# Denominator sums of three attention layers: some chunks given to accumulating DMAs, and the signs and joins of two convolutions shared out anew

## The chip, the cores and the metric

One Trainium2 chip, all 8 NeuronCores, each with one image of the batch of 8; there is no traffic between cores. The metric is device time in microseconds of the slowest core.

## The reference

Each image is 64 channels by 64x64 pixels (N = 4096 positions). Four layers follow each other; L numbers them 0 to 3, and the kernel's program treats layers 0, 1 and 3 as "attention" and layer 2 as "the middle".

```
L0: xq = fq(x); q,k,v = 1x1 convs to 32 channels (8-bit fake-quantised weights)
    z = softmax(q^T k) v ; out = fq(xq + conv1x1(fq(z), wp))
L1: q,k to 32 channels, v to 64; a = softmax(exp(-|q-k|^2 / (2 sigma^2))) ; out = x + reshape(a v)
L2: two rounds (w3, then w_pw) of
      s = sign(x + b11);  y = x + conv3x3(s, scale * sign(w)) ; y += b12 ; y = prelu(y, a1) ; y += b13
L3: q,k to 8 channels, v to 64 ; out = gamma * (softmax(q^T k) v) + x
```

A softmax needs, for each of the 4096 queries, the sum over all 4096 keys of the exponentials. The kernel forms exp(scores) with keys on the partitions, so this sum runs over the partitions and over 32 chunks of 128 keys.

## The kernel before

**Tiling.** Queries go in BLOCKS = 4 blocks of 1024, keys in CHUNKS = 32 chunks of 128: 128 steps for each attention layer, numbered g, with j = g // 32 the block and c = g % 32 the chunk. A step is one slot of a program that is laid out by hand: `TASKS[slot]`, `MAXIMA[slot]` and a few lags say what each engine does in which slot, and each engine runs its list in order and meets the others by semaphores.

**One step** in layers 0 and 3: TensorE computes the scores of 128 keys against 1024 queries into two PSUM banks (`score`, L995); ScalarE turns each half into exponentials (L833) in one of PBUF = 6 tiles `probs` (128x1024, float32); two slots later TensorE multiplies that tile with the values (`weigh`: L1020 in layer 0, L1044 in layers 1 and 3). In layer 1 ScalarE applies exp twice (L828, L808). Beside this, layers 0 and 3 find the row maxima of the next block: 64 matmuls (L1128) and 64 reductions on VectorE (L1197) for each block.

**The sums.** For each chunk somebody has to add its `probs` tile to the denominators. Three lists by layer and block say who:

- `TENSOR_CHUNKS`: TensorE multiplies the tile by ones (L1020 with `ones` in layer 0; `add_up`, L1057, in layers 1 and 3), one group of four column tiles.
- `VECTOR_CHUNKS`: VectorE adds the tile to `sum_v[j % 2]` (L1458).
- `POOL_CHUNKS`: all others; GpSimd adds the tile to `sum_p[j % 2]` (L663).

At the end of a block TensorE multiplies `sum_p` and `sum_v` by ones too (`weigh_quarters` for layer 0, `denominators` for the others). Before ScalarE writes into a `probs` tile again, six steps later, `free_probs` makes it wait until TensorE has weighed the tile and until whoever sums it has done so. GpSimd also does the fake quantisation between layer 0 and 1 (`quantise_weighted`, `quantise_end`), and small work on the maxima.

**The middle.** TensorE mixes the channels; VectorE adds the residual (`x2`, L1404) and takes signs: two `tensor_scalar` of 64 partitions (L1338), then a copy shifted by one row to the other 64 partitions (L1343), as each matmul of a convolution takes two rows of taps at once. `convolve` (L929) for block j waits for the signs of block j + 1. Then, in a ring between two engines for each of 8 tiles: VectorE scales and adds (`after_conv`, L1354), ScalarE takes the positive part (L761) and the negative part (L767), VectorE joins them (`join`, L1362), ScalarE adds the last bias (`lift`, L773).

Of the kernel before, what the change touches and what calls it, by code (L numbers as in the profile page):

```python
# [74 lines left out]
def chunks_where(taken):  # L75
# [3 lines left out]
TENSOR_CHUNKS = {0: [[2, 5, 8, 11, 14, 17, 20, 23, 25, 26, 30, 31]]  # L79
                 + [[3, 4, 7, 10, 11, 14, 17, 20, 23, 25, 27, 30, 31]] * (BLOCKS - 2)  # L80
                 + [[5, 7, 11, 13, 27, 30, 31]],
                 1: [chunks_where(lambda c: c >= 10 and c % 3 == 2 or c >= CHUNKS - 2)]
                 + [chunks_where(lambda c: c >= 10 and c % 3 == 1 or c >= CHUNKS - 2)] * (BLOCKS - 1),
                 3: [chunks_where(lambda c: c >= 9 and c % 2 or c == CHUNKS - 2)] * (BLOCKS - 1)
                 + [chunks_where(lambda c: c >= CHUNKS - 3)]}
# [3 lines left out]
                 3: [[]] * (BLOCKS - 1) + [chunks_where(lambda c: c % 2 and c < CHUNKS - 3)]}  # L89
POOL_CHUNKS = {L: [[c for c in range(CHUNKS) if c not in VECTOR_CHUNKS[L][j] and c not in TENSOR_CHUNKS[L][j]]  # L90
# [3 lines left out]
def vector_sums(L, j):  # L94

    return sum(max(len(chunks) - 1, 0) for chunks in VECTOR_CHUNKS[L][:j])

# [168 lines left out]
def lay_out_middle():  # L266
# [4 lines left out]
    for j in range(BLOCKS):  # L271
        lay(m + j, "mix", j, j)
        lay(m + j + 1, "sign", 0, j)
    for i in range(2):
        for j in range(BLOCKS):
            s = m + 3 + 5 * i + j
            lay(s, "conv", i, j, j)
            lay(s + 1, "join", i, j)
            lay(s + 2, "lift", i, j)
            if i == 0:  # L280
                lay(s + 3, "sign", 1, j)
    for slot, j, bank in ((12, 0, SPARE), (13, 1, SUMS), (14, 2, SPARE), (15, 3, SUMS)):
# [33 lines left out]
def program(nc, a_x, a_wall, a_fq, a_conv, a_convn, a_vec, a_cst, out):  # L316
    ctx = ExitStack()
    with ctx:
# [157 lines left out]
        pool_sum = sems("pool_sum")  # L476

# [32 lines left out]
        def low_places(L, j):  # L510
# [3 lines left out]
                    for t in range(2) for i, dst, row in ((0, q[L], 2 * D), (1, k[L], D))]  # L514

# [59 lines left out]
        def _(pool):  # L575
# [88 lines left out]

            for n in range(KEYS_STEP):
# [12 lines left out]
            for slot in range(SLOTS):  # L678
# [19 lines left out]
        def _(act):  # L698
# [39 lines left out]
            def task(kind, *of):  # L738
# [14 lines left out]
                elif kind == "join":  # L753
# [4 lines left out]
                    if n >= 4:  # L758

                        act.wait_ge(joined, n - 3)  # L760
                    act.activation(sim[:, n % 4, HALF:BLOCK], sim[:, n % 4, 0:HALF], ACT.Relu, bias=v((V_B12, V_B22)[i]))\  # L761
                        .then_inc(positive_ready, 1)
                    if n >= 2:
# [4 lines left out]
                        .then_inc(negative_ready, 1)  # L768
                elif kind == "lift":
# [19 lines left out]
            def free_probs(L, g):  # L789
# [9 lines left out]
                elif c in POOL_CHUNKS[user][j]:  # L799
# [48 lines left out]
        def _(pe):  # L848
# [155 lines left out]
            def weigh_quarters(j, c, p):  # L1004
# [6 lines left out]
                if last:  # L1011
# [49 lines left out]
            def denominators(L, j):  # L1061
# [117 lines left out]
        def _(dve):  # L1179
# [33 lines left out]
            def prepare():  # L1213
# [9 lines left out]
                for col, of in ((V_N11, V_B11), (V_N21, V_B21), (V_N12, V_B12), (V_N22, V_B22), (V_NA1, V_A1), (V_NA2, V_A2)):  # L1223
                    ts(v(col), v(of), -1.0, None, ALU.mult)
                step.do(tt(v(V_TMP), v(V_SIGMA), v(V_SIGMA), ALU.mult))
# [103 lines left out]
            def sign(i, j):  # L1329

                if i == 0:
                    dve.wait_ge(x2_ready, j + 1)
                src = (x2, xm)[i]
                if i == 1:
                    dve.wait_ge(xm_ready, j + 1)
                for t in range(2):
                    r0 = 1 + (2 * j + t) * ROWS
# [262 lines left out]
```

## Time and profile before

| | us |
|---|---|
| median of 3 timed runs | 922.2 |
| lowest and highest of them | 865.83 and 928.17 |
| the profiled execution | 866.27 |
| its span on the slowest core (core 5) | 864.5 |
| spans of the eight cores | 858.2 to 864.5 |
| mean granted TensorE clock, core 5 | 0.951 |

The span is the time from the first to the last instruction of a core; 1.8 us of the profiled execution lie around it. Busy shares of the span: TensorE matmuls 91%, GpSimd 70%, ScalarE 69%, VectorE 61%. The layers follow each other in time: layer 0 to 299 us, layer 1 to 543 us, the middle and the start of layer 3 to 633 us, layer 3 to the end.

### The profile page before, as it was taken

Reading aid. Unit: us, or ns where it says so; the run is one execution under the profiler, and the core shown is the slowest. Engines: PE = TensorE matmul, PEld = TensorE weight load, DVE = VectorE, ACT = ScalarE, POOL = GpSimd, SP = SyncE. Lnnn points to the kernel's source line nnn. Section 1 sums busy time; section 2 is a strip of 40 time slices with the busy share of each in tenths; the row PEclk is TensorE's granted clock in tenths of the full one; section 3 lists DMA queues with packets and bytes.
Section 4 is the critical chain, followed back from the end, with each engine's and each line's share of the span. In section 5 each row is a group of like instructions: output and inputs, shape, how many; then the busy total and the mean of one; then the engine's idle time right before and its main releaser. Section 6 shows DMA issues by size and latency. Waiting matters only on the chain.

```text
span 864.5 us, 13466 instructions; the slowest of 8 cores (858.2 to 864.5 us)
## 1 busy us (share of the span) xinstructions
PE 784.2 (91%) x5128; PEld 228.7 (26%) x5128; DVE 529.5 (61%) x755; ACT 599.0 (69%) x853; POOL 605.3 (70%) x355
## 2 busy tenths in 40 slices
PE   4789999999989979999999999866989999999997
PEld 1233333333333322222222211421222222222221
DVE  6767868768736656059230120576768788787397
ACT  1555666566677789999999999166646556656673
POOL 8605969969869966889899799100059588597595
PEclk8788999999999999999999999987569999999999
DMA  4100000000000000000000000000000000000000
GB/s 133 40 17 2 2 1 2 19 1 2 20 1 2 19 1 19 1 0 1 1 1 1 1 0 1 2 0 1 0 1 2 2 13 1 1 13 1 7 7 13
DMA packets 6113, 7.54 MB, mean 9 GB/s; under 512 B 1824, under 2 KB 4512, under 8 KB 6048
## 3 DMA queue, kind: packets, MB, share of 16 engines
q1 hardware_dynamic: 6048, 6.67, 2.8%
q8 instruction: 41, 0.67, 0.3%
q14 instruction: 24, 0.20, 0.1%
HBM read 2.86 MB, written 1.05 MB: 5 GB/s over the span
## 4 chain that ended last, share of the span: by engine, by line
PE 61%; DVE 12%; ACT 10%; issue 9%; POOL 7%; DMA 0%; ACTq 0%; DVEq 0%; SPq 0%; POOLq 0%
PE ps_o L1044 18%; PE ps_s L995 9%; PE ps_o L1020 9%; PE ps_m L1128 6%; POOL sum_p L663 5%; PE ps_d L1057 4%; DVE sum_v L1458 4%; ACT probs L808 4%; PE ps_s L1128 3%; ACT sim L828 2%; ACT probs L833 1%; PE ps_s L1104 1%; PE ps_s L1105 1%; PE ps_d L896 1%; DVE maxes L1197 1%
## 5 line engine op out<-in xcount | busy, mean ns | idle before, releaser
L663 POOL TENSOR_TENSOR sum_p<-sum_p,probs 128x1024 f32<-128x1024 f32 x199 | 490.6, 2466 | 49.5 <-ACT probs L833 26.4
L833 ACT ACTIVATE probs<-ps_s 128x512 f32<-128x512 f32 x512 | 276.5, 596 | 158.9 <-PE ps_s L995 139.9
L1044 PE MATMUL ps_o<-probs,values 128*64 128x512 f32 x1024 | 276.6, 619 | 13.9 <-ACT probs L808 9.6
L1197 DVE TENSOR_REDUCE maxes<-ps_m 128x1 f32<-128x512 f32 x252 | 167.6, 685 | 44.3 <-PE ps_m L1128 36.1
L995 PE MATMUL ps_s<-q,k 128*128 128x512 f16 x512 | 156.8, 387 | 3.8 <-ACT probs L833 2.9
L828 ACT ACTIVATE sim<-ps_s 128x1024 f32<-128x1024 f32 x128 | 130.0, 1093 | 6.7 <-PE ps_s L995 6.6
L808 ACT ACTIVATE probs<-sim 128x2048 f32<-128x2048 f32 x64 | 126.8, 1982 | 2.0 <-POOL sum_p L663 1.9
L1197 DVE TENSOR_REDUCE maxes<-ps_s 128x1 f32<-128x512 f32 x132 | 90.6, 686 | 33.7 <-PE ps_s L1128 23.4
L1128 PE MATMUL ps_m<-k,q 96*128 96x512 f16 (+1 forms) x252 | 87.5, 394 | 4.7 <-ACT q L818 3.0
L1020 PE MATMUL ps_o<-probs,values 128*32 128x256 f32 x1024 | 82.7, 394 | 1.8 <-ACT probs L833 1.5
L1458 DVE TENSOR_TENSOR sum_v<-sum_v,probs 128x1024 f32<-128x1024 f32 x32 | 72.7, 2272 | 15.9 <-ACT probs L808 8.7
L640 POOL TENSOR_SCALAR own<-own 128x8 f32<-128x8 f32 x8 | 1.6, 197 | 114.5 <-DVE own L1307 114.5
L572 DVE COPY unnorm<-ps_o 128x512 f32<-128x512 f32 x4 | 2.8, 692 | 127.6 <-PE ps_d L1057 83.5
L1044 PEld LDWEIGHTS ps_o<-probs,values 128*64 128x64 f32 x1024 | 51.2, 135 | 101.9 <-issue 60.2
L663 POOL TENSOR_TENSOR sum_p<-probs 128x1024 f32<-128x1024 f32 x12 | 29.3, 2440 | 62.4 <-ACT probs L833 47.2
L995 PEld LDWEIGHTS ps_s<-q,k 128*128 128x128 f16 x512 | 37.1, 98 | 119.4 <-issue 44.8
L995 PE MATMUL ps_s<-k,q 32*128 32x512 f16 x256 | 52.8, 390 | 1.6 <-ACT probs L833 1.6
L1128 PE MATMUL ps_s<-k,q 96*128 96x512 f16 (+1 forms) x132 | 51.9, 393 | 0.5 <-DVE maxes L1197 0.4
L1057 PE MATMUL ps_d<-probs,ones 128*32 128x256 f32 x624 | 49.4, 391 | 0.3 <-ACT probs L808 0.3
L1128 PEld LDWEIGHTS ps_m<-k,q 96*128 96x128 f16 (+1 forms) x252 | 21.0, 94 | 70.6 <-DVE maxes L1197 55.2
L1192 DVE CUSTOM_DVE_ANT_0 sim<-ps_s,sim 128x512 f32<-128x512 f32 x44 | 30.1, 691 | 11.9 <-ACT sim L787 10.4
L1020 PEld LDWEIGHTS ps_o<-probs,values 128*32 128x32 f32 x1024 | 20.4, 108 | 54.4 <-issue 41.2
(207 smaller groups left out, 699.7 us busy)
## 6 DMA issues: line engine op xcount, KB each, us to landing
xin<-in_x SPq DMA_DIRECT2D x4, 256.0 KB, 7.3
out<-x SPq DMA_DIRECT2D x4, 256.0 KB, 2.0
q<-high SPq DMA_DIRECT2D x28, 32.0 KB, 1.9
k<-high SPq DMA_DIRECT2D x28, 32.0 KB, 1.9
x<-in_convn SPq DMA_DIRECT2D x1, 576.0 KB, 9.2
q<-low SPq DMA_DIRECT2D x14, 32.0 KB, 1.9
k<-low SPq DMA_DIRECT2D x14, 32.0 KB, 1.9
wall<-in_wall SPq DMA_DIRECT2D x1, 416.0 KB, 6.5
```

The source lines that it names most:

```text
L663: tt(total[:, :], other, probs_of(L, g), ALU.add).then_inc(pool_sum[L], 1)
L808: act.activation(probs[:, to:to + 2, :], sim[:, at:at + 2, :], ACT.Exp).then_inc(probs_ready[1], 1)
L828: act.activation(sim[:, g % 4, :], s_tile(g), ACT.Exp).then_inc(sim_ready, 1)
L833: act.activation(probs_of(L, g)[:, bank(t)], landing(score_bank(L, g, t)), ACT.Exp)\
L995: mm = pe.matmul(ps_s[:, at, :], keys, queries, start=True, stop=True)
L1020: mm = pe.matmul(ps_o[D * a:D * (a + 1), col:col + width], left, right[:, a * width:(a + 1) * width], start=(c == 0 and n == 0), stop=(las ...
L1044: mm = pe.matmul(ps_o[half(t), :], values[L][:, c, :], probs_of(L, g)[:, bank(t)], start=(c == 0), stop=(c == CHUNKS - 1))
L1057: mm = pe.matmul(ps_d[D * a:D * (a + 1), 0:width], ones[:, 0:D], part[:, a * width:(a + 1) * width], start=start, stop=stop)
L1128: pe.matmul(landing(at), left, right, start=True, stop=True).then_inc(max_ready[L], 1)
L1192: dve.tensor_tensor_reduce(excess(i), landing(pair_banks(i)[0]), excess(i), 1.0, LEAST, ALU.add, ALU.max, maxes[:, at:at + 1]).then_inc(ma ...
L1197: dve.tensor_reduce(maxes[:, at:at + 1], landing(max_bank(L, i)), AX.X, ALU.max).then_inc(max_taken[L], 1)
L1458: tt(total, other, probs_of(L, g), ALU.add).then_inc(vector_sum[L], 1)
```

## The change

**Sums.** A fourth party is added: `QUEUE_CHUNKS`. For chunks of these lists GpSimd issues a DMA that copies the `probs` tile (first of its chain) to `sum_v[chain]` or adds it there (`accum_op=ALU.add`), 512 KB each. There are two chains, one for each `sum_v` tile. A chain's next DMA waits for its last one; it holds every fourth chunk.

| chunks by party | tensor | vector | pool | DMA chains |
|---|---|---|---|---|
| L0 block 0 | 12 -> 4 | 0 | 20 -> 15 | 0 -> 7 + 6 |
| L0 blocks 1, 2 | 13 -> 7 | 0 | 19 -> 12 | 0 -> 7 + 6 |
| L0 block 3 | 7 -> 3 | 15 | 10 -> 8 | 0 -> 6 |
| L1 | unchanged | unchanged | unchanged | 0 |
| L3 blocks 0 to 2 | 13 -> 4 | 0 | 19 -> 16 | 0 -> 6 + 6 |
| L3 block 3 | 3 | 14 -> 8 | 15 | 0 -> 6 |

The issue stands in GpSimd's list ahead of its own addition of the slot. `free_probs` waits for the DMA of a queue chunk. At a block's end TensorE multiplies each used `sum_v` by ones: two groups more in the first three blocks of layers 0 and 3, one more in their last.

**Convolutions.** Of the signs, VectorE keeps one half (partitions 0 to 63 of the source), GpSimd takes the other, and ScalarE makes the shifted copy (new task "below"). Of the join, the positive part (L761) is dropped: prelu(y) = y + (1 - a) * relu(-y), with `V_B12` added into `V_B13` and 1 - a in place of -a, so VectorE joins with the unclipped tile.

```
+CHAINS = 2
+QUEUE_START = {0: 3, 3: 5}
+def chained(L, j, chain):
+    if L == 1 or j == BLOCKS - 1 and chain:
+        return []
+    first = QUEUE_START[L] if j < BLOCKS - 1 else 7
+    return chunks_where(lambda c: first <= c < CHUNKS - 4 and c % (2 * CHAINS) == (3, 1)[chain])
-TENSOR_CHUNKS = {0: [[2, 5, 8, 11, 14, 17, 20, 23, 25, 26, 30, 31]]
-                 + [[3, 4, 7, 10, 11, 14, 17, 20, 23, 25, 27, 30, 31]] * (BLOCKS - 2)
-                 + [[5, 7, 11, 13, 27, 30, 31]],
+TENSOR_CHUNKS = {0: [[10, 20, 30, 31]] + [[4, 10, 12, 20, 29, 30, 31]] * (BLOCKS - 2) + [[5, 30, 31]],
-                 3: [chunks_where(lambda c: c >= 9 and c % 2 or c == CHUNKS - 2)] * (BLOCKS - 1)
-                 + [chunks_where(lambda c: c >= CHUNKS - 3)]}
+                 3: [[16, 29, 30, 31]] * (BLOCKS - 1) + [[29, 30, 31]]}
-                 3: [[]] * (BLOCKS - 1) + [chunks_where(lambda c: c % 2 and c < CHUNKS - 3)]}
+                 3: [[]] * (BLOCKS - 1) + [[1, 3, 5, 9, 13, 17, 21, 25]]}
...
+            def queue_part_of_sums(L, g):
+                j, c = g // CHUNKS, g % CHUNKS
+                for chain, chunks in enumerate(QUEUE_CHUNKS[L][j]):
+                    if c not in chunks:
+                        continue
+                    n = chunks.index(c)
+                    if n:
+                        pool.wait_ge(queue_sum[L][chain], queue_sums(L, j, chain) + 16 * n)
+                    elif block_before(L, j):
+                        pool.wait_ge(*sums_read(*block_before(L, j)))
+                    pool.wait_ge(*probs_done(L, g))
+                    total = sum_v[chain][:, :]
+                    if n == 0:
+                        pool.dma_start(total, probs_of(L, g)).then_inc(queue_sum[L][chain], 16)
+                    else:
+                        pool.dma_start(total, probs_of(L, g), accum_op=ALU.add).then_inc(queue_sum[L][chain], 16)
...
                     if before and before[0] == L:
+                        queue_part_of_sums(*before)
                         pool_part_of_sums(*before)
...
-                    act.activation(sim[:, n % 4, HALF:BLOCK], sim[:, n % 4, 0:HALF], ACT.Relu, bias=v((V_B12, V_B22)[i]))\
-                        .then_inc(positive_ready, 1)
...
+                elif kind == "below":
+                    i, j = of
+                    act.wait_ge(upper_signs[i], j + 1)
+                    act.wait_ge(lower_signs[i], j + 1)
+                    r0 = 2 * j * ROWS
+                    act_copy(padded[i][half(1), r0:r0 + 2 * ROWS, LEFT:LEFT + W],
+                             padded[i][half(0), r0 + 1:r0 + 1 + 2 * ROWS, LEFT:LEFT + W]).then_inc(sign_ready[i], 1)
...
+                for chain, chunks in enumerate(QUEUE_CHUNKS[user][j]):
+                    if c in chunks:
+                        act.wait_ge(queue_sum[user][chain], queue_sums(user, j, chain) + 16 * (chunks.index(c) + 1))
...
-                stt(part, part, v((V_NA1, V_NA2)[i]), sim[:, n % 4, HALF:BLOCK], ALU.mult, ALU.add).then_inc(joined, 1)
+                stt(part, part, v((V_NA1, V_NA2)[i]), sim[:, n % 4, 0:HALF], ALU.mult, ALU.add).then_inc(joined, 1)
```

## Rows read from the trace of the kernel before

**Rows 1.** Spans and granted clock by core: the slowest core.

```profile
core 5: 864.5 us, clock 0.951
```

**Rows 2.** Stretches: PE, PEld, DVE, ACT, POOL busy (instructions); clock, DMA share, GB/s.

```profile
126.80:189.20 62.40, 60.94 (x538) 22.10 (x536) 46.06 (x73) 38.08 (x71) 52.75 (x39) 1.00 0.03 8
...
249.20:298.60 49.40, 44.13 (x421) 15.19 (x424) 30.49 (x21) 38.48 (x75) 42.89 (x23) 1.00 0.04 10
...
542.80:600.20 57.40, 38.24 (x332) 18.66 (x332) 38.39 (x61) 23.72 (x35) 1.84 (x2) 0.88 0.00 1
600.20:633.10 32.90, 29.38 (x83) 7.12 (x83) 23.85 (x68) 18.78 (x33) 0.65 (x3) 0.54 0.00 0
...
691.00:748.40 57.40, 54.48 (x386) 12.96 (x388) 45.49 (x70) 35.24 (x66) 43.30 (x21) 1.00 0.02 6
...
804.50:864.00 59.50, 52.52 (x278) 12.62 (x276) 45.67 (x19) 35.18 (x66) 43.29 (x14) 1.00 0.03 10
```

**Rows 3.** The page's costliest group: busy us, mean ns, idle before.

```profile
L663 POOL TENSOR_TENSOR sum_p<-sum_p,probs 128x1024 f32<-128x1024 f32 x199 | 490.6, 2466 | 49.5 <-ACT probs L833 26.4
```

**Rows 4.** Timeline in layer 0: start, us, engine, line; TensorE, then ScalarE.

```profile
151.20 0.64 PE L1020 MATMUL ps_o<-probs,values 128*32 128x256 f32 x8
...
151.65 0.61 PE L1020 MATMUL ps_o<-probs,ones 128*32 128x256 f32 x8
...
153.14 1.09 ACT L833 ACTIVATE probs<-ps_s 128x512 f32<-128x512 f32 x2 [1.12 <-PE ps_s L995]
...
154.68 1.08 ACT L833 ACTIVATE probs<-ps_s 128x512 f32<-128x512 f32 x2 [0.46 <-PE ps_s L995]
```

**Rows 5.** Timeline of ScalarE and GpSimd in block 1 of layer 3.

```profile
728.05 1.08 ACT L833 ACTIVATE probs<-ps_s 128x512 f32<-128x512 f32 x2 [0.40 <-PE ps_s L995]
730.19 1.08 ACT L833 ACTIVATE probs<-ps_s 128x512 f32<-128x512 f32 x2 [1.06 <-POOL sum_p L663]
731.51 1.09 ACT L833 ACTIVATE probs<-ps_s 128x512 f32<-128x512 f32 x2 [0.23 <-PE ps_s L995]
...
727.79 2.35 POOL L663 TENSOR_TENSOR sum_p<-sum_p,probs 128x1024 f32<-128x1024 f32 x1 [0.93 <-ACT probs L833]
```

**Rows 6.** Timeline of the last block of layer 3: GpSimd, VectorE, ScalarE.

```profile
816.03 39.22 POOL L663 TENSOR_TENSOR sum_p<-sum_p,probs 128x1024 f32<-128x1024 f32 x12 [0.67 <-ACT probs L833]
...
820.07 36.26 DVE L1458 TENSOR_TENSOR sum_v<-sum_v,probs 128x1024 f32<-128x1024 f32 x11
...
849.81 2.06 ACT L833 ACTIVATE probs<-ps_s 128x512 f32<-128x512 f32 x4 [1.23 <-DVE sum_v L1458]
```

**Rows 7.** Timeline of GpSimd in the last block of layer 0.

```profile
276.76 23.26 POOL L663 TENSOR_TENSOR sum_p<-sum_p,probs 128x1024 f32<-128x1024 f32 x7
```

**Rows 8.** One store: its issue; GB/s in 40 slices of 709 to 712 us; landings.

```profile
709.35 0.37 SPq L559 DMA_DIRECT2D out<-x  x1
...
GB/s 0 0 0 0 0 0 0 0 0 0 0 0 0 0 0 55 328 328 410 328 382 355 410 410 328 110 55 0 0 0 0 0 0 0 0 0 0 0 0 0
...
out<-x SPq DMA_DIRECT2D x1, 256.0 KB, 2.1
...
x<-in_convn SPq DMA_DIRECT2D x1, 576.0 KB, 9.2
```

**Rows 9.** The chain in the second convolution; then VectorE's signs in the timeline.

```profile
577.69 0.76 DVE sim L1354
578.47 0.72 ACT sim L761
...
580.51 0.76 DVE sim L1354
...
572.64 0.97 DVE L1338 TENSOR_SCALAR padded<-z,vec 64x512 bf16<-64x512 f32 x2
```

**Rows 10.** Groups by line: busy us, mean ns, idle before.

```profile
L818 ACT ACTIVATE q<-ps_m 32x1024 f16<-32x1024 f32 x4 | 4.1, 1017 | 2.3 <-PE ps_m L904 2.2
...
L597 POOL TENSOR_SCALAR t<-x,vec 128x512 f32<-128x512 f32 x4 | 3.7, 937 | 0.0
```

More of the change, by code:

```diff
@@ L96, in vector_sums, with queue_sums @@
     return sum(max(len(chunks) - 1, 0) for chunks in VECTOR_CHUNKS[L][:j])
+def queue_sums(L, j, chain):
+    return 16 * sum(len(chunks[chain]) for chunks in QUEUE_CHUNKS[L][:j])
 def pool_sums(L, j):
@@ L476, in program @@
         pool_sum = sems("pool_sum")
+        queue_sum = {L: [sem(f"queue_sum_{L}_{chain}") for chain in range(CHAINS)] for L in (0, 3)}
         unnorm_ready = sems("unnorm_ready")
@@ L495, in program @@
         x2_ready = sem("x2_ready")
+        upper_signs = [sem(f"upper_signs{i}") for i in range(2)]
+        lower_signs = [sem(f"lower_signs{i}") for i in range(2)]
         sign_ready = [sem(f"sign_ready{i}") for i in range(2)]
@@ L514, in low_places, with half_of_signs @@
                     for t in range(2) for i, dst, row in ((0, q[L], 2 * D), (1, k[L], D))]
+        def half_of_signs(eng, i, j, t):
+            source, ready = (x2, x2_ready) if i == 0 else (xm, xm_ready)
+            eng.wait_ge(ready, j + 1)
+            r0 = 1 + (2 * j + t) * ROWS
+            return eng.tensor_scalar(padded[i][half(0), r0:r0 + ROWS, LEFT:LEFT + W],
+                                     source[half(t), bank(j)].rearrange("p (r w) -> p r w", w=W),
+                                     v((V_N11, V_N21)[i], 64 * t, 64 * t + 64), 0.5, ALU.is_ge, ALU.subtract)
         def probs_done(L, g):
@@ L693, in _ @@
                         quantise_end(*of)
+                    elif kind == "sign":
+                        i, j = of
+                        half_of_signs(pool, i, j, 1).then_inc(lower_signs[i], 1)
                     elif kind == "own":
@@ L1017, in weigh_quarters @@
                         work.append((ones[:, 0:D], sum_v[j % 2], width))
+                    for chain, chunks in enumerate(QUEUE_CHUNKS[0][j]):
+                        if chunks:
+                            pe.wait_ge(queue_sum[0][chain], queue_sums(0, j + 1, chain))
+                            work.append((ones[:, 0:D], sum_v[chain], width))
                 for n, (left, right, col) in enumerate(work):
@@ L1069, in denominators @@
                     begun = True
+                for chain, chunks in enumerate(QUEUE_CHUNKS[L][j]):
+                    if chunks:
+                        pe.wait_ge(queue_sum[L][chain], queue_sums(L, j + 1, chain))
+                        add_up(sum_v[chain], not begun, False)
+                        begun = True
                 pe.wait_ge(pool_sum[L], pool_sums(L, j + 1))
@@ L1327, in finish_tiles @@
                     dve.tensor_copy(evens[2 * D:PARTS, :], tile2[2 * D:PARTS, 0:BLOCK]).then_inc(negated_ready[3], 1)
[L1329 to L1337, printed above, removed]
-                    ins = ts(padded[i][half(0), r0:r0 + ROWS, LEFT:LEFT + W],
-                             src[half(t), bank(j)].rearrange("p (r w) -> p r w", w=W),
-                             v((V_N11, V_N21)[i], 64 * t, 64 * t + 64), 0.5, ALU.is_ge, ALU.subtract)
-                step.do(ins)
-                r0 = 2 * j * ROWS
-                dve.tensor_copy(padded[i][half(1), r0:r0 + 2 * ROWS, LEFT:LEFT + W],
-                                padded[i][half(0), r0 + 1:r0 + 1 + 2 * ROWS, LEFT:LEFT + W]).then_inc(sign_ready[i], 1)
             def after_conv(i, j, at):
@@ L1405, in task @@
                 elif kind == "sign":
-                    sign(*of)
+                    i, j = of
+                    half_of_signs(dve, i, j, 0).then_inc(upper_signs[i], 1)
                 elif kind == "conv":
```

24 lines of the change are left out of this document (15 added, 9 removed).

## The prediction, made before the changed kernel ran

> **What bounds the kernel now.** I read the spans by core first [rows 1]: the eight spans lie within 1% of each other, so one core stands for all. Then the busy times of stretches [rows 2], because the layers have different limits. In blocks 0 to 2 of layer 0 TensorE is busy 60.94 of 62.40 us, in layer 3 54.48 of 57.40: TensorE is the bound there, and the reader is to see that GpSimd has 10 us of air in the first and 14 in the second. In the last blocks of both layers (249 to 299, 804 to 864) TensorE has air and GpSimd works 42.89 of 49.40 us and 43.29 of 59.50. In the middle no engine is above 38.39 of 57.40: a chain of waits, not an engine. The page's costliest group is GpSimd's addition, 199 times 2.47 us [rows 3]; that alone says little, since it is beside TensorE in most blocks.
>
> Then the timeline, for what one step costs. In layer 0 the group of products with ones starts 0.45 us behind the group before it and delays all that follows; a step without it takes 1.54 us [rows 4]. In layer 3 a step with such a group takes 2.14 us, one without 1.32, so a pair of steps, of which one holds a group, 3.46 us [rows 5]. In the last block of layer 3 twelve additions of GpSimd take 39.22 us and eleven of VectorE 36.26 us: 3.27 and 3.30 each, where GpSimd alone needs 2.35 [rows 5, 6]. So each addition of VectorE costs one of GpSimd 0.92 us, and ScalarE waits 1.23 us in every pair of steps for VectorE's sum [rows 6]. In layer 0's last block GpSimd's additions take 23.26/7 = 3.32 us [rows 7].
>
> **The unknown prices.** No row of before shows a DMA that GpSimd issues, or one that accumulates. Two numbers are needed.
>
> t, the time an issue holds GpSimd. Below: 0.37 us, SyncE's issue of a store of 128 rows [rows 8]. Above: 2.35 us, an addition; over that the chunk would better stay one. I take 1.0 us, between them: GpSimd takes 0.94 us for 512 columns [rows 10] where VectorE takes 0.97/2 [rows 9], so twice SyncE's time at the least, and an issue reads no tile, so far less than an addition. The Trainium skill ("DMA: Bandwidth & Descriptors", section "Latency and other measured facts") puts the emission on GpSimd at about 1 us to the first byte; no row here shows it.
>
> D, from issue to landing. Below: 2.1 us, a plain store of 256 KB, of which some 0.8 us is movement at 330 to 410 GB/s, so 1.3 us is fixed [rows 8]. Above: 9.2 us, 576 KB that queue behind other loads [rows 8]. The new DMA moves 512 KB and has to read both the tile and the sum, 1024 KB, with the DMA engines otherwise idle (share 0.03 or less in rows 2): 1024/340 = 3.1 us and 1.3 fixed, D = 4.4 us, an estimate nearest to the store. Note the 3.1 us: one such DMA comes in every pair of steps, which now takes 3.46 us in layer 3, so the DMA engines go from idle to nine tenths busy. The Trainium skill ("Collectives: The Full Stack", section "The bandwidth ceiling: the fold count and why AG ≠ RS ≠ AR") says that an adding transfer runs at half the rate since it reads twice, not because the addition costs; with its fit for a copy that is 4.4 us too.
>
> **The change, part by part**, at t = 1.0 and D = 4.4.
>
> 1. *Layer 0, blocks 0 to 2.* TensorE loses 8 + 6 + 6 groups of ones and gains 2 in each block for the two `sum_v`: 14 fewer, by 0.45 us [rows 4], **-6.3 us**. This stays on TensorE's path only if GpSimd keeps up: it had 52.75 us of work in block 1 [rows 2] with 18 additions; now 11, so -16.5, and 13 issues, +13: 49 us of about 60. The issues stand ahead of the slot's own addition and behind the quantisation of the layer's end; that delay comes on top of D.
> 2. *Layer 0, block 3.* GpSimd's additions set the pace. Two fewer, -6.6 us by rows 7, six issues, +6.0: **-0.6 us**.
> 3. *Layer 3, blocks 0 to 2.* Nine groups fewer, two more. Without the group a pair of steps could take 2.64 us, but VectorE's maxima hold 45.49 us of a block [rows 2], 1.42 us a step, 2.84 a pair. Over the ten pairs from chunk 9 to 28 that is 28.4 us where 34.6 are now. GpSimd has one addition and one issue in each pair: 2.35 + 1.0 = 3.35, 33.5 us. It may run late by what a tile can wait: six steps of 1.5 us, less 1.1 for the exponential, 1.0 for the issue and 4.4 for D, leave 2.5 us. So 31.0 instead of 34.6, -3.6, and +0.9 for two groups at the end: -2.7 a block, **-8.1 us**. Next late is GpSimd, no longer TensorE, with the DMA engines at its heels (3.1 us of movement in a pair of 3.1).
> 4. *Layer 3, block 3.* GpSimd keeps 14 additions. VectorE has 7 instead of 13, so of the last 12 some 6 are free of it: 12 x 2.35 + 6 x 0.92 + 6 issues = 39.7 us against 39.22 [rows 6]. VectorE's end, 1.1 us behind GpSimd's, no longer counts, one more group of ones does (+0.45): **0 us**.
> 5. *The middle.* The ring goes from L1354 to L1354 in 2.82 us, of which L761 takes 0.72, some 0.66 of it not overlapped [rows 9]. Seven turns without it: -4.6. The signs: VectorE's two halves take 0.97 us [rows 9]; now one half, half of that, while GpSimd does the other. GpSimd's like is 0.94 us for the same columns [rows 10], so the pair of halves is no faster than before. The shifted copy moves to ScalarE, 1.0 us by rows 10, where it stands ahead of `lift` and the negative part. VectorE is relieved by over 1 us a block in the first rounds (-1), but ScalarE's copies of the second round meet the ring (+1.3). **-4.3 us**; bounds -6 and +1 (four copies and GpSimd's half fully on the path).
> 6. *At no cost*: the new vector constants at the start (two tiny additions while inputs land); VectorE's changed wait on the last block's sums, as by then TensorE has long read them. Behind the new waits on GpSimd are its own additions, and ScalarE and the block's last products wait for those; at D = 4.4 a chain's next DMA comes 4 steps later, 6.2 us or more, so that wait is over before it begins.
>
> Sum: -6.3 - 0.6 - 8.1 + 0 - 4.3 = -19.3 us. Against the profiled execution's 866.27 that gives **847 us** (span 845.2). The median of the runs shown is 922.2, the lowest 865.83: the profiled execution stands with the lowest, and my number is for such an execution, as the ratio to 866 is what the argument gives.
>
> **The rivals.**
>
> *Issues are cheap* (t = 0.5). Then part 2 gives -3.6, part 3 reaches VectorE's floor (2.85 a pair), -5.3 a block and -15.9 together, part 4 -3.0: -6.3 - 3.6 - 15.9 - 3.0 - 4.3 = -33, **833 us**. For it: SyncE's 0.37 [rows 8]. Against: GpSimd's half of VectorE's pace in rows 9 and 10.
>
> *GpSimd becomes the bound* (t = 1.5). A pair costs 3.85, 38.5 - 2.5 = 36.0 against 34.6, +2.3 a block with the two groups; part 2 +2.4, part 4 +3.0: -6.3 + 2.4 + 6.9 + 3.0 - 4.3 = +1.7, **868 us**, no change that shows. For it: GpSimd is already the releaser of the step at 730.19 [rows 5]. That the DMAs do what they say and TensorE is relieved is then true, and worth nothing.
>
> *The tiles come back late* (D too long): slower than before. A `probs` tile is held for 1.1 + 1 (behind GpSimd's running instruction) + 1.0 + D; six tiles allow one step in a sixth of it. It decides from D = 6 x 1.73 - 3.1 = 7.3 us in layer 3 on. At the upper bound of 9.2 us a step takes 2.05 us: +0.3 on 22 steps of three blocks of layer 3 (+21), +0.1 on 25 of three of layer 0 (+7), +0.4 to 0.5 in both last blocks (+19), less about 12 from ones and middle: +35, **about 900 us**. For it: the two chains together want 1 MB read in every pair of steps, about all that rows 8 show the engines to move; if one DMA needs 4 us of movement and not 3.1, they queue and D grows from one to the next. Against: a tile has packets of whole rows of 4 KB, the store has 2 KB, and there is next to no other traffic.
>
> The Trainium skill ("SBUF — State Buffer", section "Who interferes with whom") has a rule that speaks against the change: descriptors that GpSimd writes starve while VectorE copies or scales in a mode with two ports. In this kernel it would strike in the middle and at VectorE's copies in layer 0's end; the additions at 3.27 against 2.35 us [rows 5, 6] show that the two do lock each other. In blocks 0 to 2 VectorE mostly reduces from PSUM, GpSimd's addition there keeps its 2.35 us, and I give the rule no term.
>
> The clock: from 600.20 to 633.10 us it is 0.54 with TensorE busy 29.38 us [rows 2], that is near its lower level of 1.2 GHz. Whether a shorter middle moves that fall I can't say; I take zero, and 3 us on either side for the range.
>
> **How the numbers follow.** The forecast (838 to 855 us) 0.39; cheap issues 0.18; GpSimd bound 0.25; late tiles 0.16; the middle lost as well, or the DMAs not overlapping at all, 0.02. The range takes in the first three with their bounds: 830 to 876 us. A measurement of this kernel can tell about 2% from no change, here 849 and 884. Faster by over 2%: all of the cheap case, over two thirds of the forecast's and a little of the third, 0.48; within 2%: 0.35; slower: 0.17.
>
> **What would show it.** In the profile after: GpSimd's issues (their own row, t) and their landing (D); the groups of ones 17 fewer in layer 0 and 20 in layer 3; layer 0's blocks 2 us shorter; layer 3's pairs at 3.1 us with GpSimd as releaser of L833; L761 gone and the ring at 2.15 us. I am wrong if ScalarE waits for landings (D), if GpSimd is busy without a break in blocks 1 and 2 (t), or if the ring is held up by the copy.

## The result and the profile after

The changed kernel takes 855.9 us (median of 4 runs, 852.86 to 856.84). The ratio to the kernel before is **0.988, 95% interval 0.986 to 0.990**: 1.2% faster, 10 us of 866, where 19 had been forecast. (All ratios here, and the medians of the experiments, leave out runs in the slow state, in which the cores of a die show a lower clock; the median of 894.0 us of the kernel before, run beside it, still has them in it.) The profiled execution took 855.46 us.

Spans by core, after; the rows answer to [rows 1]:

```profile
core 1: 853.7 us, clock 0.938
...
core 4: 847.1 us, clock 0.950
...
core 6: 845.9 us, clock 0.950
```

Before, the eight cores lay within 6.3 us; now they lie 7.8 apart, and the slowest have the lowest clock. Stretches of core 1, the slowest; columns as in [rows 2]: length, busy time of PE, PEld, DVE, ACT, POOL, granted clock, DMA share, GB/s. They are blocks 1 and 3 of layer 0, the two convolutions up to the last L1409, from there to the first wide maximum, block 1 and block 3 of layer 3.

```profile
121.10:183.50 62.40, 60.90 (x506) 21.48 (x504) 46.16 (x73) 38.02 (x72) 47.19 (x45) 0.97 0.57 117
...
242.30:297.50 55.20, 48.82 (x405) 15.76 (x408) 26.65 (x21) 38.56 (x75) 37.83 (x27) 0.88 0.31 67
...
553.50:580.90 27.40, 20.10 (x200) 11.86 (x200) 16.38 (x27) 17.38 (x21) 16.47 (x8) 0.94 0.00 1
580.90:598.50 17.60, 13.66 (x49) 3.94 (x46) 10.26 (x13) 8.50 (x11) 0.00 (x0) 0.61 0.00 1
...
698.50:752.40 53.90, 50.22 (x334) 12.19 (x330) 46.14 (x69) 35.23 (x65) 45.72 (x31) 1.00 0.58 123
794.20:853.70 59.50, 52.21 (x302) 13.12 (x298) 27.89 (x13) 35.43 (x66) 40.65 (x20) 1.00 0.28 63
```

The same for core 4, block 1 of layer 0 and the stretch between convolutions and wide maxima:

```profile
119.80:180.50 60.70, 59.19 (x506) 21.11 (x504) 46.10 (x73) 37.99 (x71) 47.49 (x46) 1.00 0.58 120
...
577.90:591.70 13.80, 8.12 (x48) 2.33 (x44) 9.34 (x13) 8.11 (x11) 0.00 (x0) 1.00 0.01 1
```

A stage runs here from the first exponential of a block to that of the next. Medians over the eight cores, in us:

| stage | before | after | forecast of the difference |
|---|---|---|---|
| L0 blocks 0, 1, 2 | 58.0, 62.5, 60.0 | 54.5, 60.7, 58.8 | -6.3, came -6.5 |
| L0 block 3 | 49.4 | **55.0** | -0.6, came **+5.6** |
| L1 | 255.3 | 256.2 | 0, came +0.9, all in its tail |
| convolutions | 29.1 | 27.4 | -4.3 with the next line, came -1.7 |
| to the first wide maximum, wide maxima | 15.4, 34.6 | 14.2, 34.9 | came -0.9 |
| L3 blocks 0, 1, 2 | 57.7, 57.4, 56.1 | 54.2, 53.9, 52.8 | -8.1, came -10.3 |
| L3 block 3 | 60.0 | 59.6 | 0, came -0.4 |

These differences add to -13.3 us. The slowest core gains less, 864.5 - 853.7 = 10.8, as it spends more time at the lower clock: core 1 takes 62.4 us for block 1 of layer 0 at 0.97 where core 4 takes 60.7 at 1.00, and 17.6 us at 0.61 where core 4 takes 13.8 at 1.00, with 49 and 48 matmuls.

**The two prices.** The page's group of GpSimd's additions, which answers to [rows 3], that of the accumulating issues, and the landings:

```profile
L693 POOL TENSOR_TENSOR sum_p<-sum_p,probs 128x1024 f32<-128x1024 f32 x169 | 421.3, 2493 | 39.9 <-ACT probs L892 20.9
...
L713 POOL DMA_DIRECT2D sum_v<-probs x73 | 71.7, 989 | 23.4 <-ACT probs L892 17.1
...
sum_v<-probs POOLq DMA_DIRECT2D x87, 512.0 KB, 4.7
```

GpSimd in the last block of layer 3, timeline:

```profile
822.18 0.86 POOL L713 DMA_DIRECT2D sum_v<-probs  x1
822.79 5.95 POOL L693 TENSOR_TENSOR sum_p<-sum_p,probs 128x1024 f32<-128x1024 f32 x2
828.68 0.87 POOL L713 DMA_DIRECT2D sum_v<-probs  x1
829.29 5.17 POOL L693 TENSOR_TENSOR sum_p<-sum_p,probs 128x1024 f32<-128x1024 f32 x2
```

The issue's record is 0.87 us long, but the addition behind it starts 0.61 us after the issue does: t = 0.61 (0.56 to 0.93 on core 1 wherever GpSimd goes straight on, 0.63 at the median), where I took 1.0. The record says nothing of the data: it ends after 0.87 us, the landing comes after 4.7. That fits the Trainium skill ("Perfetto Trace Analysis", section "Per-instruction lifecycle: what the profiler-reported window actually captures"), by which the window of such a DMA ends when its descriptors are written, not when the data has moved. D = 4.7 by the profile's page, where I took 4.4. The first DMA of a chain copies and doesn't add; the trace has it both ways, by source line on core 1, L711 and then L713:

```profile
DMA to landing us min/median/max: 2.9/3.0/3.9
...
DMA to landing us min/median/max: 4.5/4.9/8.1
```

So adding costs 1.9 us more than copying for the same 512 KB. The Trainium skill ("DMA: Bandwidth & Descriptors", section "Anatomy of one DMA — SWDGE (gpsimd) path", its fit of 2.0 us and 436 GB/s) gives 3.2 us for the copy, and an estimate of 4.4 if the bytes count twice; the trace has 3.0 and 4.9. The DMA engines are busy 0.58 of a block of layer 3, 12 DMAs: 0.58 x 53.9 / 12 = 2.6 us each, not my 3.1, so they stayed under the pace of a pair of steps, and in block 1 of layer 3 GpSimd waits for no landing.

**Layer 3.** What ScalarE waited for in block 1, where before [rows 5] GpSimd released it at 730.19:

```profile
ACT probs L892 <- PE ps_s L1054: 18.2, 30, 2.1
ACT unnorm L754 <- PE ps_d L1120: 0.5, 1, 0.5
```

No wait for GpSimd and none for a landing: TensorE, busy 50.22 of 53.90 us, is still the bound. The twenty steps of which I wrote take 30.6 us, by the starts of ScalarE's exponentials.

**The last block of layer 0.** GpSimd, then ScalarE, on core 1:

```profile
262.39 0.89 POOL L713 DMA_DIRECT2D sum_v<-probs  x1 [0.24 <-DMA sum_v<-probs]
...
268.64 2.13 POOL L631 TENSOR_TENSOR x<-x,t 128x512 f32<-128x512 f32 x1
270.73 3.32 POOL L693 TENSOR_TENSOR sum_p<-sum_p,probs 128x1024 f32<-128x1024 f32 x1
273.99 0.89 POOL L713 DMA_DIRECT2D sum_v<-probs  x1
...
260.73 8.85 ACT L892 ACTIVATE probs<-ps_s 128x512 f32<-128x512 f32 x16 [2.09 <-PE ps_s L1054]
274.13 2.06 ACT L892 ACTIVATE probs<-ps_s 128x512 f32<-128x512 f32 x4 [4.54 <-POOL sum_p L693]
...
278.72 2.06 ACT L892 ACTIVATE probs<-ps_s 128x512 f32<-128x512 f32 x4 [1.96 <-DMA sum_v<-probs]
```

From 263.0 to 270.8 us GpSimd quantises (five instructions, L627 to L631). Behind it stand the addition of chunk 13 and the issue for chunk 15. ScalarE meanwhile makes eight steps, 11 to 18, at 1.11 us each, uses up the six tiles, and then waits 4.54 us for chunk 13's tile and 1.96 for the landing of chunk 15. Chunk 15's tile was written by 266.3 (the fifth of the eight steps), issued at 273.99 and back at 278.65: held for 12.4 us. TensorE has less to do in turn, and its clock falls. Two stretches of core 1, before and during the fall:

```profile
260.00:274.00 14.00, 11.67 (x97) 3.12 (x96) 10.32 (x6) 8.68 (x16) 13.40 (x9) 1.00 0.30 77
274.10:287.80 13.70, 12.57 (x59) 3.63 (x59) 3.44 (x4) 7.33 (x15) 7.27 (x5) 0.50 0.61 124
```

In the second the clock is at its lower level, 1.2 GHz, and TensorE does 59 matmuls in the time in which it did 97. The timeline shows one such group of products, 1.08 us long where [rows 4] have 0.64 for the same form:

```profile
283.90 1.08 PE L1083 MATMUL ps_o<-probs,values 128*32 128x256 f32 x8
```

The cores of this same execution tell the waits and the fall apart. Core 0, ScalarE, then its whole block and its fall:

```profile
274.54 2.07 ACT L892 ACTIVATE probs<-ps_s 128x512 f32<-128x512 f32 x4 [4.55 <-POOL sum_p L693]
...
279.06 2.07 ACT L892 ACTIVATE probs<-ps_s 128x512 f32<-128x512 f32 x4 [1.88 <-DMA sum_v<-probs]
...
242.60:294.00 51.40, 44.62 (x405) 14.87 (x408) 26.65 (x21) 38.38 (x75) 37.87 (x26) 0.97 0.34 72
274.80:278.20 3.40, 3.01 (x19) 0.64 (x19) 0.99 (x2) 2.38 (x5) 2.88 (x2) 0.50 0.76 145
```

Core 0 has the same two waits, but its clock is low for 3.4 us instead of 13.7, and its block takes 51.4 us where the other seven take 54.8 to 55.2. Against the 49.4 us of before, core 0 thus loses 2.0 us by the waits and a short fall, and the others lose some 3.6 more by a long one. Why core 0's clock came back sooner, no run shows.

**The middle.** VectorE's timeline on core 1, then GpSimd's, then two pieces of the chain:

```profile
578.62 0.75 DVE L1409 SCALAR_TENSOR_TENSOR sim<-ps_s,vec,z 128x512 f32<-128x512 f32 x1
...
580.82 0.74 DVE L1409 SCALAR_TENSOR_TENSOR sim<-ps_s,vec,z 128x512 f32<-128x512 f32 x1
...
554.20 8.26 POOL L542 TENSOR_SCALAR padded<-x,vec 64x512 bf16<-64x512 f32 x4 [1.91 <-DVE x L1459]
...
569.95 1.06 ACT padded L754
...
571.15 2.79 PE ps_s L988 x12
```

A turn of the ring takes 2.20 us here and 2.28 on average over the six turns (2.82 before, [rows 9]). But GpSimd needs 8.26/4 = 2.07 us for its half of the signs, not 0.94, so the first L1409 comes 7.94 us after the first residual instead of 7.19. Between the convolutions 5.77 us pass from the last L1409 of one to the first of the other instead of 5.05: the chain leads over ScalarE's copy at 569.95. The first matmul of the second convolution starts 2.96 us after the last L1409 of the first, 2.24 before; from there to the next L1409 both kernels take 2.81, so TensorE's clock is not the cause. Six turns (three in each convolution) save 0.53 each, -3.2, the two starts cost 0.75 + 0.72, together -1.7.

### The profile page after: what moved, and what is told of

It is laid out like the page before. It is cut to its first block, busy times and chain, and to the rows that moved or that the text cites. A ratio compares the mean times of both kernels' runs of the same rounds, so it can differ in the third digit from the quotient of the medians.

```text
span 853.7 us, 12983 instructions; the slowest of 8 cores (845.9 to 853.7 us)
## 1 busy us (share of the span) xinstructions
PE 776.4 (91%) x4832; PEld 224.1 (26%) x4832; DVE 500.9 (59%) x735; ACT 603.1 (71%) x853; POOL 609.4 (71%) x420
## 4 chain that ended last, share of the span: by engine, by line
PE 64%; issue 10%; ACT 10%; DVE 7%; POOL 7%; DMA 2%; ACTq 0%; SPq 0%; DVEq 0%; POOLq 0%
PE ps_o L1107 20%; PE ps_s L1054 11%; PE ps_o L1083 8%; PE ps_m L1196 6%; POOL sum_p L693 4%; PE ps_s L1196 4%; ACT probs L867 3%; PE ps_d L1120 3%; ACT sim L887 2%; PE ps_d L955 1%; DMA sum_v<-probs 1%; ACT probs L892 1%; PE ps_s L1172 1%; PE ps_d L1149 1%; PE ps_s L1173 1%
## 5 line engine op out<-in xcount | busy, mean ns | idle before, releaser
L693 POOL TENSOR_TENSOR sum_p<-sum_p,probs 128x1024 f32<-128x1024 f32 x169 | 421.3, 2493 | 39.9 <-ACT probs L892 20.9
L1054 PE MATMUL ps_s<-q,k 128*128 128x512 f16 x512 | 160.0, 394 | 5.2 <-ACT probs L892 4.5
L713 POOL DMA_DIRECT2D sum_v<-probs x73 | 71.7, 989 | 23.4 <-ACT probs L892 17.1
L1083 PE MATMUL ps_o<-probs,values 128*32 128x256 f32 x1024 | 85.1, 404 | 0.3 <-ACT unnorm L754 0.3
L1107 PEld LDWEIGHTS ps_o<-probs,values 128*64 128x64 f32 x1024 | 51.4, 135 | 100.3 <-issue 56.4
L670 POOL TENSOR_SCALAR own<-own 128x8 f32<-128x8 f32 x8 | 3.9, 483 | 84.4 <-DVE own L1379 84.4
L1514 DVE TENSOR_TENSOR sum_v<-sum_v,probs 128x1024 f32<-128x1024 f32 x26 | 50.3, 1934 | 22.7 <-ACT probs L892 14.3
L1196 PE MATMUL ps_s<-k,q 96*128 96x512 f16 (+1 forms) x132 | 52.9, 400 | 0.6 <-DVE maxes L1265 0.4
L843 ACT ACTIVATE sim<-ps_s 128x512 f32<-128x512 f32 x44 | 26.2, 597 | 13.9 <-PE ps_s L1178 7.1
```

The source lines that it names most:

```text
L693: tt(total[:, :], other, probs_of(L, g), ALU.add).then_inc(pool_sum[L], 1)
L713: pool.dma_start(total, probs_of(L, g), accum_op=ALU.add).then_inc(queue_sum[L][chain], 16)
L1054: mm = pe.matmul(ps_s[:, at, :], keys, queries, start=True, stop=True)
L1083: mm = pe.matmul(ps_o[D * a:D * (a + 1), col:col + width], left, right[:, a * width:(a + 1) * width], start=(c == 0 and n == 0), stop=(las ...
L1107: mm = pe.matmul(ps_o[half(t), :], values[L][:, c, :], probs_of(L, g)[:, bank(t)], start=(c == 0), stop=(c == CHUNKS - 1))
L1196: pe.matmul(landing(at), left, right, start=True, stop=True).then_inc(max_ready[L], 1)
```

## The experiments

Theory A ("A" below): each stage keeps its own difference. The loss is layer 0's last block, where the chunks that TensorE had beside the quantisation went to GpSimd and its DMA, and the middle gains less because GpSimd's signs and ScalarE's copies are late. Rivals are with each run. All ratios are to the kernel before, with the 95% interval; "..." marks what is left out of an edit.

**block3_old.** Layer 0's last block by the lists of before.

```
-                 + [[5, 30, 31]],
+                 + [[5, 7, 11, 13, 27, 30, 31]],
...
-    if L == 1 or j == BLOCKS - 1 and chain:
+    if L == 1 or j == BLOCKS - 1 and (chain or L == 0):
```

> The changed kernel with layer 0's last block given back its old lists (7 chunks by TensorE, 15 VectorE, 10 GpSimd, no DMA). Stage times on the eight cores put 5.5 us of loss into that block (49.4 to 55.0 us). Theory A: the DMAs' landings, queued behind GpSimd's late quantisation, starve ScalarE there: the block returns to 49.4 us, no clock fall at 274 us, and the time is 5 to 6 us below the changed kernel, about 850 us. Rival B: the loss is a fall of TensorE's clock by chance of when gaps come: the block then stays at about 53 to 55 us or the loss turns up next door. Rival C: GpSimd's quantisation is slowed whatever the lists: the block stays at 55.

Measured 845.8 us, **0.977 (0.975 to 0.978)**, the fastest of all. The block takes 48.7 us at full clock, on core 4:

```profile
239.20:287.90 48.70, 44.90 (x437) 15.55 (x440) 30.45 (x21) 38.41 (x74) 41.29 (x22) 1.00 0.05 11
```

The kernel is 10 us faster than the changed one, where A had 5 to 6: the block gives 6.3, and in the profiled executions the middle of the eight spans falls by 7.6 (848.6 to 841.0). Most of the rest is on the slowest core, whose clock is low for less time afterwards (its stretch behind the convolutions takes 14.8 us, not 17.6); that the list is the cause of that part isn't shown.

**block3_tensor.** No DMA in that block either (`chained` as in block3_old), but TensorE takes all six chunks of the chain, every fourth to the end.

```
+                 + [[5, 7, 11, 15, 19, 23, 27, 30, 31]],
```

> The changed kernel; in layer 0's last block the six chunks of the DMA chain go to TensorE (nine groups of ones), GpSimd keeps its 8 chunks, VectorE its 15. With the old lists the block takes 48.7 us, with DMAs 55.0. Theory A: it is the DMA's landing that starves ScalarE, not GpSimd's number of additions or the lists as such: the block takes 46 to 49 us, as GpSimd also has two additions fewer than in the old lists. Rival B: any list with this order of GpSimd's chunks (9 and 13 around the quantisation) stalls: 52 to 55 us.

Measured 848.0 us, 0.981 (0.976 to 0.985); the block takes 48.7 us on all cores, with the clock up. GpSimd still adds chunk 13 behind the quantisation, and no step waits for it there. It isn't the exact old list that matters, but that something near the quantisation needs no GpSimd.

**block3_late_chain.** The same up to chunk 15, and the chain of DMAs begins at chunk 19, behind the quantisation.

```
+                 + [[5, 7, 11, 15, 30, 31]],
...
-    first = QUEUE_START[L] if j < BLOCKS - 1 else 7
+    first = QUEUE_START[L] if j < BLOCKS - 1 else 19 if L == 0 else 7
```

> As block3_tensor, but only chunks 7, 11 and 15 go to TensorE; 19, 23 and 27, which come after GpSimd's quantisation, stay with the DMA chain. Theory A (a DMA hurts where its issue stands behind GpSimd's quantisation of 8 to 11 us, and its 4.7 us come on top): the block takes 48 to 50 us with three DMAs. Rival B (a landing of 4.7 us is too long for this block's pace of 1.1 to 1.5 us a step wherever it stands): 51 to 54 us.

Measured 849.0 us, 0.980 (0.978 to 0.982), and the block is the shortest of any kernel, 47.7 us. The stretch on core 0, then GpSimd's and ScalarE's timeline:

```profile
242.80:290.50 47.70, 44.48 (x429) 15.39 (x432) 27.12 (x21) 38.21 (x74) 36.75 (x23) 1.00 0.19 44
...
276.26 0.64 POOL L711 DMA_DIRECT2D sum_v<-probs  x1
...
280.39 0.89 POOL L713 DMA_DIRECT2D sum_v<-probs  x1 [0.53 <-ACT probs L892]
...
280.00 2.09 ACT L892 ACTIVATE probs<-ps_s 128x512 f32<-128x512 f32 x4
```

Its three DMAs land after 3.4 to 5.3 us, and ScalarE waits for none of them: they do no harm once nothing long stands ahead of their issue. The whole is no faster than block3_old all the same: blocks 1 and 2 of layer 3 take 55.4 and 54.4 us at the median instead of 53.9 and 52.8, with a fall of the clock in each. Why they come there stays open; the medians of middle_old and best_of_both have the same two.

**block3_warm.** The changed kernel with eight matmuls on nothing in each of the slots 16 to 19 of that block.

```
+    for slot in (16, 17, 18, 19):
+        lay(START[0] + 3 * CHUNKS + slot, "warm", 8)
```

> The changed kernel with four times 8 idle matmuls (of zeros, into a free bank) in layer 0's last block, slots 16 to 19, where TensorE waits for ScalarE and its clock then falls to half for 13.6 us. They compute nothing of the result. Theory A (the stall comes first and the fall of the clock doubles it): the clock stays up, the block falls from 55.0 to 50 to 53 us. Rival B (the waits for the landings alone make the 5.5 us): the block stays at 54 to 57 us although the clock stays up.

Measured 854.1 us, 0.987 (0.984 to 0.989). The block takes 52.9 us, at full clock, on all cores; core 4, then what ScalarE waits for there (us, times, longest):

```profile
243.70:296.60 52.90, 49.96 (x437) 17.64 (x440) 25.70 (x21) 38.33 (x74) 37.83 (x26) 1.00 0.33 70
...
ACT probs L895 <- PE ps_s L1057: 12.0, 7, 2.8
```

With matmuls in the gap no core has the fall, so the stall comes first and the fall after it. But 52.9 is not the price of the waits alone: ScalarE waits here for TensorE, which has the added matmuls to do, and no longer for GpSimd or a landing. That is why core 0 of the changed kernel, at 51.4 us, is the better measure: of the 5.6 us some 3.6 are the long fall, and 2.0 what is lost without it. block3_late_chain shows that both go with the place of the chunks.

**middle_old.** New sums, the middle of before.

```
-                stt(part, part, v((V_NA1, V_NA2)[i]), sim[:, n % 4, 0:HALF], ALU.mult, ALU.add).then_inc(joined, 1)
+                stt(part, part, v((V_NA1, V_NA2)[i]), sim[:, n % 4, HALF:BLOCK], ALU.mult, ALU.add).then_inc(joined, 1)
... and the Relu on ScalarE, both halves of the signs and the copy on VectorE, as before
```

> The sums of the changed kernel with the middle of the kernel before. The middle gave 1.7 us from the first residual to the last scaling, not 4.3. Theory A (the new middle is still a small gain of 1 to 2 us before clock effects): this kernel is 0 to 2 us slower than the changed one, and its middle is 29.1 us again. Rival B (the new middle costs as much by later clock falls, stages of 17.5 us where 15.4 were, as it gives): this kernel is as fast or up to 3 us faster, and tiles take 15.4 us on all cores.

Measured 856.9 us, 0.990 (0.988 to 0.992); the interval overlaps that of the changed kernel, 0.986 to 0.990. The convolutions take 29.1 us and the stretch behind them 15.4 on all cores, as before. In its stages the new middle gives 2.6 us (1.7 and 0.9); in the whole time some 1 to 2 us, not clear of the noise.

**halves_swapped.** GpSimd takes the signs of the lower partitions, VectorE those of the upper.

```
-                        half_of_signs(pool, i, j, 1).then_inc(lower_signs[i], 1)
+                        half_of_signs(pool, i, j, 0).then_inc(lower_signs[i], 1)
...
-                    half_of_signs(dve, i, j, 0).then_inc(upper_signs[i], 1)
+                    half_of_signs(dve, i, j, 1).then_inc(upper_signs[i], 1)
```

> The changed kernel, but GpSimd takes the signs of the lower 64 partitions (read and written in the same partitions) and VectorE those of the upper 64. GpSimd's half takes 2.06 us in the changed kernel, 2.2 times the 0.94 us I took. Theory A: crossing from partitions 64 to 127 to 0 to 63 is what makes it slow: it falls to 0.9 to 1.2 us, the middle gets 1 to 3 us shorter. Rival B: the comparison and the bfloat16 output are slow on GpSimd wherever they lie: still 2.0 us, no change in time.

Measured 854.5 us, 0.987 (0.985 to 0.989), the convolutions 27.4 us: no change. By source line, duration in ns (min/median/max), GpSimd and VectorE on the same form:

```profile
L542 DVE TENSOR_SCALAR padded<-x,vec x4: 485/486/601, 554.9 to 562.8; 64x512 bf16<-64x512 f32 x4
L542 POOL TENSOR_SCALAR padded<-x,vec x4: 1989/1990/2321, 554.9 to 561.2; 64x512 bf16<-64x512 f32 x4
```

GpSimd's 2 us have nothing to do with writing to other partitions than it reads. It takes four times VectorE's time for this instruction.

**signs_on_vector.** Both halves on VectorE again, the copy still on ScalarE.

```
-                        half_of_signs(pool, i, j, 1).then_inc(lower_signs[i], 1)
...
+                    half_of_signs(dve, i, j, 1).then_inc(lower_signs[i], 1)
```

> The changed kernel, but VectorE takes both halves of the signs; the shifted copy stays on ScalarE, the single-part join stays. Theory A: GpSimd's 2.06 us are on the path from x2 to the convolution, VectorE's 0.97 for both are shorter: the middle falls from 27.4 us to 25 to 26.5, the kernel 1 to 2 us faster. Rival B: VectorE's ring takes the additional 0.49 us eight times: no gain or up to 2 us slower.

Measured 853.5 us, 0.986 (0.984 to 0.988). VectorE's timeline on core 4, from its first residual to the first tile of the second convolution:

```profile
552.06 0.69 DVE L1456 TENSOR_TENSOR x<-ps_s,x 128x512 f32<-128x512 f32 x1 [2.12 <-PE ps_s L971]
...
559.13 0.75 DVE L1406 SCALAR_TENSOR_TENSOR sim<-ps_s,vec,x 128x512 f32<-128x512 f32 x1 [0.63 <-PE ps_s L985]
...
566.34 0.74 DVE L1406 SCALAR_TENSOR_TENSOR sim<-ps_s,vec,x 128x512 f32<-128x512 f32 x1
...
572.19 0.75 DVE L1406 SCALAR_TENSOR_TENSOR sim<-ps_s,vec,z 128x512 f32<-128x512 f32 x1 [2.34 <-PE ps_s L985]
```

The first start is back at 7.07 us (559.13 - 552.06), so GpSimd's slow half was that delay. The gap between the convolutions stays at 5.85 us (572.19 - 566.34), so it is not GpSimd's; six of the eight cores have 5.45 to 5.58, but there the clock is still up for the first matmuls, and on all of them the first matmul starts no sooner (3.03 us after the last L1406, for 2.96). VectorE's second half now lengthens the turns of the first convolution from 2.29 to 2.40 us. A had expected convolutions of 25 to 26.5 us; they take 26.9, for 27.4 in the changed kernel. That the copy on ScalarE makes the gap is read from the chain only: no kernel has it back on VectorE alone.

**best_of_both.** block3_old and signs_on_vector together.

> block3_old and signs_on_vector together: layer 0's last block by the old lists, both halves of the signs on VectorE. Stage times add: 48.7 us for the block, 26.9 for the middle, so about 844 us or 0.975 of the kernel before. Rival: the middle's gain is lost in the tiles behind it, 846 us as block3_old.

Measured 847.7 us, 0.979 (0.977 to 0.982), no better than block3_old alone. The middle keeps its shorter 26.7 us, but blocks 1 and 2 of layer 3 take 55.4 and 54.4 instead of 53.9 and 52.8, with a fall of the clock in each (0.97 on all cores); block 0 gives 1.1 of that back. The two gains don't add.

**layer0_old.** The lists of before in all four blocks of layer 0.

```
+TENSOR_CHUNKS = {0: [[2, 5, 8, 11, 14, 17, 20, 23, 25, 26, 30, 31]]
+                 + [[3, 4, 7, 10, 11, 14, 17, 20, 23, 25, 27, 30, 31]] * (BLOCKS - 2) + [[5, 7, 11, 13, 27, 30, 31]],
...
+    if L <= 1 or j == BLOCKS - 1 and chain:
```

> The lists of the kernel before for all four blocks of layer 0, everything else of the changed kernel. Theory A (each stage keeps its own gain): blocks 0 to 2 of layer 0 take 57.9, 62.5 and 60.0 us and block 3 takes 49.4 as before, about 6 us more than the kernel with only block 3's old lists in blocks 0 to 2 and 6 less than the changed kernel in block 3; ratio 0.983 to 0.988, about the changed kernel's 0.988. Rival: the three blocks' shorter time comes from elsewhere (a fall of the clock that moved), then they don't come back to 180.4 us, and the ratio stays at 0.977.

Measured 857.2 us, 0.990 (0.988 to 0.993): the blocks take 57.7, 62.5, 60.0 and 49.6 us. Compared with block3_old the three blocks cost 5.9 us more, the whole time 11; what makes the rest isn't shown. The changed kernel's DMAs in layer 0 give 6.5 and take 5.6: for layer 0 as a whole the change was worth nothing that shows, and this run says so directly, as its interval overlaps the changed kernel's.

**layer3_old.** block3_old, and the lists of before in blocks 0 to 2 of layer 3.

```
+                 3: [chunks_where(lambda c: c >= 9 and c % 2 or c == CHUNKS - 2)] * (BLOCKS - 1)
...
+    if L == 1 or j == BLOCKS - 1 and (chain or L == 0) or L == 3 and j < BLOCKS - 1:
```

> The lists of the kernel before for block 3 of layer 0 and for blocks 0 to 2 of layer 3; the rest of the changed kernel. Theory A: blocks 0 to 2 of layer 3 go back from 54.2, 53.9 and 52.8 us to 57.7, 57.4 and 56.1 (10 us more), ratio 0.987 to 0.990. Rival: part of the 10 us was not the sums' (a shorter middle that let the clock rise sooner), then they take 55 to 56 us and the ratio is 0.980 to 0.984.

Measured 857.8 us, 0.992 (0.989 to 0.994), a little above A's figure: blocks 0 to 2 of layer 3 are back at 58.8, 57.4 and 56.1 us, 12 us more in the time than block3_old. Block 2 on core 1, to be held against block 1 of layer 3 above:

```profile
740.70:796.80 56.10, 53.97 (x378) 12.83 (x376) 41.79 (x64) 35.19 (x66) 43.33 (x21) 1.00 0.02 6
```

TensorE's busy time makes the block's length in both: 53.97 of 56.10 here, 50.22 of 53.90 there.

## Why the prediction was right or wrong

855.9 us is in the range but 9 above the 847, outside the forecast's own 838 to 855, and the change is within 2% where "faster" had the larger chance. That it is no further off is partly luck: layer 3 gave 2.2 us more than forecast, for another reason than I gave.

1. *Layer 0, blocks 0 to 2*: right, -6.5 for -6.3, though block by block it is -3.4, -1.8 and -1.2 for -2.7, -1.8 and -1.8. Block 1 lost 60.94 - 59.19 = 1.75 us of TensorE's work with four groups, 0.44 each [rows 2, 4]. On cores 0, 1 and 3 a fall of the clock takes 1.7 of it back.
2. *Layer 0, block 3*: **wrong, and the largest miss**, +5.6 for -0.6. The failed step is "two fewer, -6.6 us, six issues, +6.0": a sum over GpSimd's work, blind to where it stands. I had the term in hand ("behind the quantisation of the layer's end; that delay comes on top of D") and put it into blocks 0 to 2 without a price. TensorE's old chunks 7, 11 and 13 lay beside that quantisation; without them tiles wait for GpSimd (4.54 us) and a landing (1.96). On core 0 that costs 2.0 us against before; on the other cores a long fall of the clock, which no core has when the gap is filled (block3_warm), adds some 3.6, and the prediction had no term for it in this part.
3. *Layer 3, blocks 0 to 2*: the sign and nearly the size right, -10.3 for -8.1, the reason wrong. t was 0.61 and not 1.0, so GpSimd didn't become the next bound, nor did it release ScalarE. With that t my own rival ("issues are cheap") would have given -15.9, to VectorE's floor of 28.4 us for twenty steps; they take 30.6. TensorE's work fell from 54.48 to 50.22 us a block, and the block by 3.5 of those 4.3. The step that failed is the floor: I took the next engine's busy time where TensorE's own was the higher.
4. *Layer 3, block 3*: -0.4 for 0, but by luck. The lower t makes six issues some 2.3 us cheaper than in the sum, and ScalarE waits 2.9 us for landings, for which the sum had nothing; the two about cancel. Core 1, 807 to 845 us:

```profile
ACT probs L892 <- DMA sum_v<-probs: 2.9, 3, 1.8
```

5. *The middle*: the term is mis-sized, -2.6 for -4.3. The ring came nearly as said (2.28 us on average for 2.15, and six turns, not seven), ScalarE's copy too (1.06 for 1.0). GpSimd's half was priced by another instruction of the same columns, 0.94 us; it takes 2.07. I wrote that the pair of halves would be "no faster than before"; it is 1.1 us slower, and stands ahead of the first convolution.
6. *At no cost*: the waits in blocks 0 to 2, yes. But the tail of layer 1, from its last block's first exponential to the first residual, grew by 0.9 us, without an edit in it. The spread of the inverses there, on core 1, after and then before:

```profile
547.14 1.97 PE L1149 MATMUL ps_d<-inverses,cst 128*64 128x256 f32 x8 [2.56 <-DVE inverses L1474]
```

```profile
544.89 1.08 PE L1081 MATMUL ps_d<-inverses,cst 128*64 128x256 f32 x8 [2.55 <-DVE inverses L1418]
```

The same eight matmuls behind the same wait, at half the clock. layer0_old and layer3_old show 72.8 us for the stage, as before, the changed kernel 73.7. The clock was the open term of 3 us on either side; it cost that in the median and some 2.5 more on the slowest core.

Of the rivals, *late tiles* had the mechanism of the miss. I let it decide by D over a whole block, from 7.3 us on; D was 4.7 to 4.9, and it decided at one place, where 7.7 us of waiting for GpSimd came ahead of D. By the Trainium skill ("SBUF — State Buffer", section "Who interferes with whom") GpSimd's descriptors can starve beside VectorE's copies, a rule to which I gave no term. In this block it plays no part: VectorE adds there, and the issues have their usual 0.89 us, while an addition of GpSimd takes 3.32 us beside VectorE's, as before [rows 7]. No run here shows an issue that VectorE's copies held up; the longest records of issues, 1.5 to 1.7 us in layer 3, lie beside its reductions.

## What to carry to other kernels

An engine's work summed over a block says whether it can keep up, not whether it is there in time: for each piece of work that moves to an in-order engine, look at what stands ahead of it at that very slot, and compare with the steps that the buffers allow. A DMA that adds is a good third party for sums if its issue is never behind something long. A stall in the engines that feed TensorE can cost more by the fall of its clock than by itself. And where a schedule is this tight, judge an edit by its stage on each core first: falls of the clock elsewhere move the time by 1 to 4 us, as much as the smaller gains, and they do so without any edit too. In four executions of the changed kernel core 4 took 847.1, 848.4, 848.3 and 855.0 us, at a mean clock of 0.950, 0.948, 0.950 and 0.939.

## What the runs showed of the hardware

- An accumulating DMA of 128x1024 float32 within SBUF, issued by GpSimd, lands after 4.9 us at the median (4.5 to 8.1), a plain copy of the same size after 3.0; either holds GpSimd for some 0.6 us.
- GpSimd's compare-and-subtract of 64x512 from float32 to bf16 takes 2.0 us, VectorE's 0.49: a ratio of four. For additions of 128x1024 the ratio is two, 2.35 us against 1.2 for VectorE's shortest; where both add at once each takes 3.3.
- A fall of the granted clock costs 1 to 4 us, and cores that run the same instructions differ in whether they have one, and for how long: block 1 of layer 0 takes 60.7 or 62.4 us, the stretch behind the convolutions 13.8, 14.8 or 17.6, block 3 of layer 0 in the changed kernel 51.4 or 55. What decides it, no run shows. On the slowest core the mean clock of the wide maxima is 0.54 before and 0.55 after.
